# A Mamba block between two ternary FFNs: the first pass gets its own order for its last two steps, and -exp(A) moves into it

## The chip, the cores and the metric

One NeuronCore of a Trainium2 chip runs the whole program in one launch. The metric is the device time of one execution in microseconds. Matrix products run on TensorE (PE), elementwise work on VectorE (DVE), ScalarE (ACT) and GpSimd (POOL); SyncE (SP) issues nearly all DMAs. Each engine executes its instructions in program order, and semaphores tie the engines together.

## The reference

Input x is 4096 x 1024 (float32), D = 1024, 16 states, rank 64.

```
def _ffn(x, weight, bias):
    scale = mean(abs(weight))
    w_t = clip(round(weight / (scale + EPS)), -1, 1)
    return x @ (w_t * scale).T + bias

def _mamba(x, ...):
    u, z = split(x @ W_in.T, 2)
    u = silu(conv_b + sum(conv_w[:, k] * up[:, k:k + L] for k in range(4)))     # causal, 4 taps
    x_dbl = u @ W_xproj.T                                # dt_r (64), Bm (16), Cm (16)
    dt = softplus(dt_r @ W_dt.T + b_dt)
    A = -exp(A_log)
    h = exp(dt * A) * h + dt * Bm * u                     # scan over the 4096 tokens
    y = (h . Cm + u * Dskip) * silu(z)
    return y @ W_out.T

x = x + 0.5 * _ffn(_layernorm(x))
x = x + _mamba(_layernorm(x))
x = x + 0.5 * _ffn(_layernorm(x))
```

## The kernel before

There are two passes, each a block of its own: all engines meet between them, and the second pass starts when every store of the first has landed.

The first pass goes over 8 chunks of 512 tokens (T1; C1 = 8) in steps of 128 tokens (j = 0 to 3), as a pipeline of three stages that are in different chunks at the same time: the FFN stage (`f_on`: layer norm, transposes, ternary FFN, second layer norm) is in chunk i + 1, the u stage (`u_on`) in chunk i, the s stage (`s_on`) in chunk i - 1. The u stage makes the u half of W_in, 8 groups of 128 channels: a product on PE (`u_product`, 24 matmuls), a copy on ScalarE (`u_work`, tile `up`), the 4-tap convolution on VectorE (`conv`, tile `acc`), silu on ScalarE (`silu`, tile `u`). The s stage consists of 18 units, listed in `units`: one "x" (the product with W_xproj over all 8 groups of u, tile `xdbl`), one "c" (the transposed C part), eight "y" (transpose of u, times Dskip on VectorE, to scratch) and eight "d": one matmul with W_dt, then softplus as relu, abs, exp and ln on ScalarE and four passes on VectorE (`res`, `dt`), then dt * u on GpSimd (`dtu`), then two stores. Unit v of the list uses PSUM bank v % 2 of `p_s`, so each unit on PE waits until unit v - 2 has been read. exp, ln and silu each bring a table load with them when another of them ran before.

The order is written by hand: `drive` calls `step(i, par, j, f_on, u_on, s_on)` for each engine. The last two groups of four steps are those in which the FFN stage has ended: chunk 7 in the u stage beside chunk 6 in the s stage, then chunk 7 alone in the s stage. They run through the same `step` as all others, with two u products and four to five units to a step; the copy and silu of the eighth group of a chunk fall into the first step of the next.

The second pass starts on each engine with a prologue. SP issues neg_a, the four dt and two dtu loads of chunk 0 in turn, ct, b, a column of chunk 1's dt (`edge_dt`), y, xz. ScalarE makes neg_a = -exp(A_log). GpSimd multiplies `edge_dt` with neg_a (`edge_argument`), ScalarE takes the exp of it (`edge_decays`): the factors that carry the state from chunk 0 to chunk 1. Behind it GpSimd starts the products of the scan, two for each of 16 states (`times_b`, tile `dbu`), ScalarE the decays (`decays`, tile `p_da`), VectorE the scans (`scans`, tile `h`), and PE transposes each state and makes the z, output and FFN products. That goes on for 16 chunks of 256 tokens.

Of the kernel before, what the change touches and what calls it, by code (L numbers as in the profile page):

```python
# [14 lines left out]
P = 128  # L15
L, D = 4096, 1024
NS = 16
# [57 lines left out]
def first_pass(nc, sem, ins, tern, wu_all, consts, ident, split_dram, dram):  # L75
# [10 lines left out]
    with ExitStack() as ctx:  # L86
# [83 lines left out]
        dt_stored = [sem(f"dt_stored{i}") for i in range(2)]  # L170

# [48 lines left out]
        def drive(eng, step, prologue=None):  # L220
# [11 lines left out]
            for j in range(TT1):  # L232
                step(C1 - 1, (C1 - 1) % 2, j, False, True, True)
            for j in range(TT1):
                step(C1, C1 % 2, j, False, False, True)

        with nc.Block() as block:
            @block.sync
            def _(sp):
# [5 lines left out]
                         (dskip[:], ins["Dskip"].partition_broadcast(P))]  # L245
# [34 lines left out]
                def s_stores(d, j, phase):  # L280
                    for v, kind, g in s_units(j, phase, "xcy") + s_units_before(j, phase):
# [20 lines left out]

                def step(i, par, j, f_on, u_on, s_on):
# [8 lines left out]
                    if j == 0 and turned(k, f_on):  # L312
                        for b in range(2):
                            wait_alone(sp, tr_split[1][b], k)
                        for a in range(2):
                            sp.dma_start(dram["xz"][bass.ds(i * 2, 2), a].rearrange("h p n -> p h n"),
                                         xz[par][:, a].rearrange("p h k t -> p h (k t)")).then_inc(xz_stored[par], 16)
# [12 lines left out]
                drive(sp, step)  # L330
# [12 lines left out]
            def _(pool):  # L343
# [13 lines left out]

                def s_work(d, dpar, j, phase):
                    for v, kind, g in s_units_before(j, phase):
                        q = d * G + g  # L360
                        wait(pool, dt_done, q + 1)
                        wait(pool, dt_stored[g % 2], (d * (G // 2) + g // 2) * 32)
                        nc.gpsimd.tensor_tensor(dtu[g % 2], dt[g % 2][:], u[dpar][:, g, :], ALU.mult).then_inc(dtu_done, 1)  # L363
# [24 lines left out]
                drive(pool, step, prologue)  # L388

            @block.scalar  # L390
            def _(act):
# [26 lines left out]
                def s_work(d, j, phase):  # L418
                    for v, kind, g in s_units(j, phase, "xd"):
# [6 lines left out]
                        if kind == "d":  # L426
                            q = d * G + g

                            wait(act, s_full[v % 2], d * NU + v // 2 + 1)
                            wait(act, dt_done, q - 1)  # L430
                            if isinstance(d, int) and d == 0:
                                act.wait_ge(w_item_done, ITEMS)
                                for b in range(2):
                                    act.wait_ge(parts_stored[b], 16 * 4)
                            nc.scalar.activation(rel[g % 2], p_s[v % 2][:], ACT.Relu, bias=dt_b[:, g:g + 1])
                            nc.scalar.activation(ex[g % 2], p_s[v % 2][:], ACT.Abs, bias=dt_b[:, g:g + 1]
                                                 ).then_inc(s_free[v % 2], 1)
                            wait(act, s_free[v % 2], d * NU + v // 2 + 1)
                            nc.scalar.activation(ex[g % 2], ex[g % 2], ACT.Exp, scale=-1.0).then_inc(exp_done, 1)
                            wait(act, exp_done, q + 1)  # L440
                            nc.scalar.activation(lg[g % 2], ex[g % 2], ACT.Ln, bias=1.0).then_inc(ln_done, 1)
# [24 lines left out]
                def step(i, par, j, f_on, u_on, s_on):  # L466
# [1053 lines left out]
```

## Time and profile before

| | |
|---|---|
| median of 3 runs | 2877.29 us (2876.44 to 2885.26) |
| profiled execution | 2876.51 us, span of its instructions 2874.4 us |
| busy, share of the span | PE 84%, DVE 83%, ACT 71%, POOL 64% |
| first pass | to about 1083 us |
| steady part of the first pass, 500 to 600 us | PE 90.68, DVE 66.03, ACT 66.80, POOL 22.05 of 100 us busy |
| last two groups of steps | about 938 to 1082 us |

Times in the rows are microseconds from the start of the span. "Idle before" an instruction is the idle time of its engine just ahead of it, with what ended it. A busy PE isn't PE at its peak, since matmuls are pipelined. The granted clock is the share of TensorE's full speed that was granted in a stretch: 1.00 is 2.4 GHz, 0.50 is 1.2 GHz.

### The profile page before, as it was taken

The page shows a single profiled execution, that of the slowest core. Times are in us where ns is not written, and L with a number is a line of the kernel's source. Part 1 is how long each engine was busy: PE and PEld are TensorE (multiplying, and loading weights), DVE is VectorE, ACT ScalarE, POOL GpSimd, SP SyncE. Part 2 cuts the span into 40 slices and gives each one's busy share as a digit, 9 for nine tenths or more (in the row PEclk, how much of TensorE's full clock was granted, in tenths as well). Part 3 has the DMA queues.
Part 4 walks back from the last instruction along what each step waited for, and adds up shares of the span by engine and source line. Part 5 has one row for each costly group of instructions (what it writes and reads, how often), then busy time and mean ns, then how long its engine had stood idle before and what let it go on. Part 6 is the DMA issues. An engine that isn't in the chain of part 4 may idle for free.

```text
span 2874.4 us, 37734 instructions
## 1 busy us (share of the span) xinstructions
PE 2412.2 (84%) x12448; PEld 1386.4 (48%) x12448; DVE 2379.2 (83%) x3197; ACT 2044.6 (71%) x3775; POOL 1845.6 (64%) x1449
## 2 busy tenths in 40 slices
PE   3577998998998843698998998998998998998988
PEld 1233444444443313555555555555555555555554
DVE  6556667667667556999999999999999999999992
ACT  2233667667657675788888888888888888888883
POOL 1112223222222117999999999999999999999991
PEclk8788999999999866799999999999999999999999
DMA  6553333333232337657767767766767767767744
GB/s 206 176 205 139 126 107 114 115 114 122 100 133 87 112 107 247 159 131 169 169 151 169 168 155 167 171 149 169 170 148 167 170 148 170 168 147 171 171 104 101
DMA packets 200289, 429.25 MB, mean 149 GB/s; under 512 B 44512, under 2 KB 93920, under 8 KB 199840
## 3 DMA queue, kind: packets, MB, share of 16 engines
q1 hardware_dynamic: 160928, 284.23, 29.8%
q0 software_dynamic: 39168, 142.62, 26.7%
q8 instruction: 100, 1.64, 0.2%
q14 instruction: 93, 0.76, 0.1%
HBM read 190.86 MB, written 110.10 MB: 105 GB/s over the span
## 4 chain that ended last, share of the span: by engine, by line
POOL 33%; DVE 14%; PE 8%; issue 7%; ACT 0%; DMA 0%; POOLq 0%; SPq 0%; DVEq 0%; ACTq 0%
POOL dbu L1075 25%; DVE h L1294 9%; POOL y L1094 4%; PE p_g L1432 3%; DVE y L1307 3%; PE p_ht L1398 2%; POOL y L1109 1%; PE p_g L1441 1%; POOL dbu L1080 1%; PE p_g L1422 1%; POOL x L1113 1%; DVE x L1341 0%; POOL carry L1086 0%; DVE x L1331 0%; POOL small L70 0%
## 5 line engine op out<-in xcount | busy, mean ns | idle before, releaser
L1075 POOL TENSOR_TENSOR dbu<-dtu,bb 128x1024 f32<-128x1024 f32 x512 | 1268.3, 2612 | 20.3 <-DVE h L1294 20.0
L1294 DVE TENSOR_TENSOR_SCAN h<-p_da,dbu 128x512 f32<-128x512 f32 x1024 | 1187.3, 1207 | 34.7 <-POOL dbu L1080 18.1
L1168 ACT ACTIVATE p_da<-dt,neg_a 128x255 f32<-128x255 f32 x2048 | 879.6, 467 | 243.6 <-DVE h L1294 237.9
L1398 PE MATMUL p_ht<-ident,h 128*128 128x128 f32 x4096 | 564.3, 297 | 131.5 <-DVE h L1294 130.8
L1398 PEld LDWEIGHTS p_ht<-ident,h 128*128 128x128 f32 x4096 | 513.6, 154 | 208.2 <-DVE h L1294 183.3
L1307 DVE SCALAR_TENSOR_TENSOR y<-p_ht,ct,y 128x1024 f32<-128x1024 f32 x272 | 345.1, 1269 | 19.3 <-PE p_ht L1398 19.0
L714 PE MATMUL p_u<-xz,wu 128*128 128x512 f16 x1536 | 350.0, 385 | 6.8 <-DVE xz L508 6.2
L1432 PE MATMUL p_g<-wo,tokt 128*128 128x512 f16 x1536 | 352.3, 387 | 2.9 <-ACT tokt L1211 1.6
L1441 PE MATMUL p_g<-wz,xz 128*128 128x512 f16 x1536 | 344.5, 381 | 0.0
L70 POOL TENSOR_TENSOR small<-small,consts 128x1 f32<-128x1 f32 x96 | 68.8, 717 | 423.4 <-DVE small L63 423.4
L363 POOL TENSOR_TENSOR late<-dt,u 128x512 f32<-128x512 f32 x64 | 81.6, 1274 | 376.5 <-DVE dt L561 376.5
L705 PE MATMUL p_ffn<-tern,xt 128*128 128x512 f16 x1024 | 258.3, 416 | 22.8 <-DVE xt L508 22.8
L1191 ACT ACTIVATE y_part<-p_ht,ct 128x1024 f32<-128x1024 f32 x224 | 246.5, 1100 | 33.5 <-PE p_ht L1398 29.9
L714 PEld LDWEIGHTS p_u<-xz,wu 128*128 128x128 f16 x1536 | 150.3, 99 | 199.6 <-issue 29.4
L1432 PEld LDWEIGHTS p_g<-wo,tokt 128*128 128x128 f16 x1536 | 153.4, 100 | 181.2 <-issue 17.2
L1094 POOL DMA_DIRECT2D y<-y_part x224 | 201.6, 900 | 58.8 <-issue 45.3
L1422 PE MATMUL p_g<-tern,tokt 128*128 128x512 f16 x1024 | 230.9, 379 | 3.4 <-ACT tokt L1211 2.3
L1441 PEld LDWEIGHTS p_g<-wz,xz 128*128 128x128 f16 x1536 | 151.3, 99 | 168.9 <-issue 3.2
L395 ACT ACTIVATE xn<-xin,small 128x1024 f32<-128x1024 f32 x32 | 39.7, 1241 | 238.6 <-POOL small L72 238.6
L693 PE MATMUL p_tr<-ident,xn 128*128 128x128 f32 x512 | 89.9, 333 | 124.8 <-DVE xt L508 77.7
L705 PEld LDWEIGHTS p_ffn<-tern,xt 128*128 128x128 f16 x1024 | 109.6, 107 | 161.5 <-issue 64.9
L1422 PEld LDWEIGHTS p_g<-tern,tokt 128*128 128x128 f16 x1024 | 99.5, 98 | 112.9 <-ACT tokt L1211 3.1
(118 smaller groups left out, 2805.4 us busy)
## 6 DMA issues: line engine op xcount, KB each, us to landing
y<-y_part POOLq DMA_DIRECT2D x224, 512.0 KB, 5.7
bb<-b_scratch SPq DMA_DIRECT2D x128, 256.0 KB, 4.0
xin<-in_x SPq DMA_DIRECT2D x32, 512.0 KB, 5.4
x_scratch<-x SPq DMA_DIRECT2D x32, 512.0 KB, 5.2
xz_scratch<-xz SPq DMA_DIRECT2D x16, 1024.0 KB, 6.2
y_scratch<-late SPq DMA_DIRECT2D x32, 512.0 KB, 5.4
dt_scratch<-dt SPq DMA_DIRECT2D x64, 256.0 KB, 2.1
dtu_scratch<-late SPq DMA_DIRECT2D x64, 256.0 KB, 2.4
```

The lines of the kernel that those rows point to most:

```text
L705: mm = nc.tensor.matmul(p_ffn[h][:], xt[:, a, g, :], tern[:, g, h * HALF:(h + 1) * HALF], start=(g == 0 and a == 0), stop=(g == G - 1 and ...
L714: mm = nc.tensor.matmul(p_u[g % 2][:].rearrange("p (h t) -> p h t", h=2), wu[wa][:, kk, g * P:(g + 1) * P], xz[par][:, xa, :, kk, :], star ...
L1075: nc.gpsimd.tensor_tensor(state[:, 4 * f:4 * f + 4, :], dtu[k % 3][:], bb[n // NB % 2][:, n % NB:n % NB + 1, :].to_broadcast([P, G // 2, T2]),
L1094: pool.dma_start(into[:], part[part_of(c, n) % 3][:], accum_op=ALU.add).then_inc(done, 16)
L1168: ins_ = nc.scalar.activation(p_da[p % 2][:, k * T2 + 1:(k + 1) * T2], dt[m % NR][:, k, 1:], ACT.Exp, scale=neg_a[:, g, n:n + 1])
L1191: nc.scalar.activation(into[:], p_ht[1][:], ACT.Copy, scale=ct[par][:, 1, n:n + 1]).then_inc(y_added[1], 1)
L1294: nc.vector.tensor_tensor_scan(h[n % 2][:, 2 * p:2 * p + 2, :].rearrange("p g t -> p (g t)"), p_da[p % 2][:], dbu[n % 2][:, 2 * p:2 * p + ...
L1307: nc.vector.scalar_tensor_tensor(out=y[par][t][:], in0=p_ht[t][:], scalar=ct[par][:, t, n:n + 1], in1=y[par][t][:], op0=ALU.mult, op1=ALU. ...
L1398: mm = nc.tensor.transpose(p_ht[t][:, g * P:(g + 1) * P], h[n % 2][:, g, t * P:(t + 1) * P], ident[:])
L1422: mm = nc.tensor.matmul(p_g[b][:], tokt[:, a, g, :], tern[:, g, cols], start=(n == 0), stop=(n == 2 * G - 1))
L1432: mm = nc.tensor.matmul(p_g[b][:], tokt[:, ta, g, :], wo[:, wa, g, cols], start=(n == 0), stop=(n == 3 * G - 1))
L1441: mm = nc.tensor.matmul(p_g[b][:], xz[:, xa, g, t * P:(t + 1) * P], wz[:, wa, g, cols], start=(n == 0), stop=(n == 3 * G - 1))
```

## The change

In the first pass a `tail` takes the place of the last eight steps on each engine. Its first part has eight beats. A beat is one u product of chunk 7 and, behind it, the units of chunk 6 in `BEATS`; ScalarE makes in each beat the copy, the softplus and the silu, VectorE the convolution, the softplus of the beat before and then the c and y units. The last beat holds two softplus. In the second part ScalarE makes the softplus of chunk 7 in pairs: relu and abs of both, then exp of both, then ln of both, with rings of four buffers (two of them in `xin` and `xn`, which are no longer used by then). VectorE and SP follow lists of unit numbers. In all chunks the matmuls of the "x" unit wait for the silu of their own group, one after the other, instead of all for the last. neg_a is loaded with the constants of the first pass, an eighth one, and -exp is made by ScalarE at the end of chunk 0's steps. In the second pass SP issues b first and each dtu ahead of its dt's; `edge_argument` for chunk 1 stands behind the third state's products on GpSimd, `edge_decays` in the fifth state on ScalarE.

```
+        BEATS = [(0, 1), (2, 3, 4), (5, 6), (7, 8), (9, 10), (11, 12), (13, 14), (15, 16, 17)]
+        LAST, LPAR = C1 - 1, (C1 - 1) % 2
+        last_rel = rel + [xin[0][:, 0:T1], xin[0][:, T1:2 * T1]]
+        last_ex = ex + [xin[1][:, 0:T1], xin[1][:, T1:2 * T1]]
+        last_lg = lg + [xn[0][:, 0:T1], xn[0][:, T1:2 * T1]]
...
+        def softplus_ring(d, g):
+            if d == LAST:
+                return last_rel[g % 4], last_ex[g % 4], last_lg[g % 4]
+            return rel[g % 2], ex[g % 2], lg[g % 2]
...
-            for j in range(TT1):
-                step(C1 - 1, (C1 - 1) % 2, j, False, True, True)
-            for j in range(TT1):
-                step(C1, C1 % 2, j, False, False, True)
+            tail()
...
@@ first pass, block.sync
+                         (neg_a[:], ins["A_log"].rearrange("(g p) n -> p g n", p=P))]
...
+                def tail():
+                    store_xz(LAST, LPAR)
+                    for v, (kind, g) in enumerate(units):
+                        s_store(LAST - 1, v, kind, g)
+                    for v in (1, 2, 3, 7, 4, 6, 12, 8, 9, 11, 13, 17, 15, 16):
+                        s_store(LAST, v, *units[v])
...
@@ first pass, block.gpsimd
+                def tail():
+                    for d in (LAST - 1, LAST):
+                        for g in range(G):
+                            times_u(d, d % 2, g)
...
@@ first pass, block.scalar
+                def relu_abs(d, v, g):
+                    q = d * G + g
+                    into, mag, _ = softplus_ring(d, g)
+                    wait(act, s_full[v % 2], d * NU + v // 2 + 1)
+                    wait(act, dt_done, q - 3 if d == LAST and g >= 4 else q - 1)
...
+                    nc.scalar.activation(into, p_s[v % 2][:], ACT.Relu, bias=dt_b[:, g:g + 1])
+                    nc.scalar.activation(mag, p_s[v % 2][:], ACT.Abs, bias=dt_b[:, g:g + 1]).then_inc(s_free[v % 2], 1)
...
+                def tail():
...
+                    u_work(LAST - 1, G - 1)
+                    silu(LAST - 1, 1 - LPAR, G - 1)
+                    for b in range(G):
+                        u_work(LAST, b)
+                        for unit in beat_units(b, "xd"):
+                            s_unit(LAST - 1, *unit)
+                        silu(LAST, LPAR, b)
+                    s_unit(LAST, units.index(("x", 0)), "x", 0)
+                    for g in range(0, G, 2):
+                        pair = [(units.index(("d", g + k)), g + k) for k in range(2)]
+                        for v, gg in pair:
+                            relu_abs(LAST, v, gg)
+                        for v, gg in pair:
+                            softplus_exp(LAST, v, gg)
+                        for v, gg in pair:
+                            softplus_ln(LAST, gg)
...
-                    act.wait_ge(const_loaded, 16 * 7)
+                    act.wait_ge(const_loaded, 16 * 8)
...
+                    if i == 0 and j == TT1 - 1:
+                        nc.scalar.activation(neg_a[:], neg_a[:], ACT.Exp).then_inc(a_done, 1)
+                        act.wait_ge(a_done, 1)
+                        nc.scalar.mul(neg_a[:], neg_a[:], -1.0).then_inc(a_done, 1)
...
@@ first pass, block.vector
+                def tail():
...
+                    conv(LAST - 1, G - 1)
+                    s_unit(LAST - 1, 0, "y", 0)
+                    for b in range(G):
+                        conv(LAST, b)
+                        if b:
+                            for unit in beat_units(b - 1, "d"):
+                                s_unit(LAST - 1, *unit)
+                            for unit in beat_units(b, "cy"):
+                                s_unit(LAST - 1, *unit)
+                    for unit in beat_units(G - 1, "d"):
+                        s_unit(LAST - 1, *unit)
+                    for v in (0, 2, 3, 5, 7, 4, 6, 10, 12, 8, 9, 14, 11, 13, 17, 15, 16):
+                        s_unit(LAST, v, *units[v])
...
@@ first pass, block.tensor
-                            wait(pe, silu_done, d * G + G)
                             for q in range(G):
+                                wait(pe, silu_done, d * G + q + 1)
                                 mm = nc.tensor.matmul(ps[0:R + 2 * NS, :], wx[:, q, :], u[dpar][:, q, :],
...
+                def tail():
+                    turn(1, L // P - 1)
+                    s_unit(LAST - 1, 1 - LPAR, 0, "y", 0)
...
+                    for b in range(G):
+                        u_product(LAST, LPAR, b)
+                        for unit in beat_units(b, "xycd")[0 if b else 1:]:
+                            s_unit(LAST - 1, 1 - LPAR, *unit)
+                    for v, (kind, g) in enumerate(units):
+                        s_unit(LAST, LPAR, v, kind, g)
...
@@ second pass, block.sync
-                        sp.dma_start(neg_a[:], ins["A_log"].rearrange("(g p) n -> p g n", p=P)).then_inc(const_loaded, 16)
+                    load_b(0, 0)
                     for f in range(2):
+                        load_dtu(0, f)
                         load_dt(0, 2 * f)
                         load_dt(0, 2 * f + 1)
-                        load_dtu(0, f)
                     load_scan(0, 0)
-                    load_b(0, 0)
                     load_edge(1)
...
@@ second pass, block.gpsimd
-                    pool.wait_ge(a_done, 2)
                     pool.wait_ge(carry_set, 1)
-                    edge_argument(1, 1)
...
+                            if isinstance(i, int) and i == 0 and n == 2:
+                                edge_argument(1, 1)
...
@@ second pass, block.scalar
-                    act.wait_ge(const_loaded, 16)
-                    nc.scalar.activation(neg_a[:], neg_a[:], ACT.Exp).then_inc(a_done, 1)
-                    act.wait_ge(a_done, 1)
-                    nc.scalar.mul(neg_a[:], neg_a[:], -1.0).then_inc(a_done, 1)
-                    act.wait_ge(a_done, 2)
                     act.wait_ge(da_zeroed, 4)
-                    edge_decays(0, 1, 1)
...
+                            if isinstance(i, int) and i == 0 and n == 4:
+                                edge_decays(0, 1, 1)
```

## Rows read from the trace of the kernel before

**Rows 1.** Chain of waits, in order of time: start us, us, what.

```profile
1088.14 6.58 DMA edge_dt<-dt_scratch
...
1095.40 4.61 POOL dbu L1075 x2
```

**Rows 2.** Windows: length; busy us (count) of PE, PEld, DVE, ACT, POOL; granted clock; DMA.

```profile
993.00:998.00 5.00, 4.77 (x10) 1.80 (x11) 4.71 (x8) 4.94 (x7) 1.27 (x1) 0.50 0.00 2
...
1036.00:1080.00 44.00, 18.72 (x40) 7.06 (x38) 23.73 (x38) 39.94 (x48) 10.11 (x8) 0.58 0.38 132
```

**Rows 3.** Timeline of ScalarE and TensorE: start us, us, engine, line, operation [idle before].

```profile
277.05 7.08 PE L730 MATMUL p_s<-u,wx 128*96 128x512 f32 x16 [0.44 <-ACT u L416]
...
956.86 0.69 ACT L406 ACTIVATE up<-p_u,consts 128x512 f32<-128x512 f32 x1 [4.07 <-PE p_u L714]
...
981.25 0.67 ACT L406 ACTIVATE up<-p_u,consts 128x512 f32<-128x512 f32 x1
...
981.82 0.68 ACT L435 ACTIVATE late<-p_s,dt_b 128x512 f32<-128x512 f32 x1
...
982.08 5.34 PE L714 MATMUL p_u<-xz,wu 128*128 128x512 f16 x24
...
987.35 1.12 PE L743 MATMUL p_s<-xdbl,wdt 64*128 64x512 f32 x2
...
988.80 0.67 ACT L406 ACTIVATE up<-p_u,consts 128x512 f32<-128x512 f32 x1
...
1024.81 9.46 PE L730 MATMUL p_s<-u,wx 128*96 128x512 f32 x16 [9.65 <-ACT u L416]
```

**Rows 4.** Timeline of VectorE, three single passes.

```profile
900.34 0.42 DVE L552 TENSOR_SCALAR res<-late 128x512 f32<-128x512 f32 x1
...
984.17 0.75 DVE L527 SCALAR_TENSOR_TENSOR acc<-up,conv_w,acc 128x512 f32<-128x512 f32 x1
...
1012.99 1.63 DVE L554 TENSOR_TENSOR res<-late,res 128x512 f32<-128x512 f32 x1
```

**Rows 5.** Timeline of the last step, ScalarE and VectorE.

```profile
1036.65 0.69 ACT L435 ACTIVATE late<-p_s,dt_b 128x512 f32<-128x512 f32 x1 [1.76 <-PE p_s L743]
...
1041.70 0.67 ACT L435 ACTIVATE late<-p_s,dt_b 128x512 f32<-128x512 f32 x1
...
1077.81 0.69 DVE L561 TENSOR_TENSOR dt<-res,late 128x512 f32<-128x512 f32 x1
```

**Rows 6.** Groups of instructions, 937 to 1081 us: busy us, mean ns, idle before.

```profile
L441 ACT ACT_TABLE_LOAD x16 | 20.5, 1283 | 0.3
```

**Rows 7.** Timeline of SP's queue at the start of pass two.

```profile
1083.42 0.37 SPq L997 DMA_DIRECT2D neg_a<-in_A_log  x1
...
1084.93 0.43 SPq L942 DMA_DIRECT2D dtu<-dtu_scratch  x1
...
1086.36 0.43 SPq L942 DMA_DIRECT2D dtu<-dtu_scratch  x1
...
1092.53 0.61 SPq L964 DMA_DIRECT2D bb<-b_scratch  x1
```

**Rows 8.** DMA issues at 1084.9, 1086.4, 1092.5, 1083.4: count, KB, us to landing.

```profile
dtu<-dtu_scratch SPq DMA_DIRECT2D x1, 512.0 KB, 5.7
...
dtu<-dtu_scratch SPq DMA_DIRECT2D x1, 512.0 KB, 7.0
...
bb<-b_scratch SPq DMA_DIRECT2D x1, 256.0 KB, 8.0
...
neg_a<-in_A_log SPq DMA_DIRECT2D x1, 64.0 KB, 2.2
```

**Rows 9.** Line of the x product: TensorE waited for (us, times).

```profile
  ACT u L416: 16.1, 7
```

**Rows 10.** Timeline of the first loads.

```profile
14.78 4.20 SPq L275 DMA_DIRECT2D dt_b<-in_b_dt  x1
...
23.58 1.06 ACT L446 ACTIVATE half_bias<-half_bias 128x1024 f32<-128x1024 f32 x1 [15.20 <-DMA dskip<-in_Dskip]
```

More of the change, by code:

```diff
@@ L312, in step @@
                     if j == 0 and turned(k, f_on):
[L313 to L317, printed above, removed]
+                        store_xz(i, par)
                     if k == 2:
@@ L328, in step @@
                         s_stores(i - 1, j, 3)
-                drive(sp, step)
+                drive(sp, step, None, tail)
                 for b in range(2):
@@ L418, in s_work, with s_unit @@
                 def s_work(d, j, phase):
-                    for v, kind, g in s_units(j, phase, "xd"):
+                    for unit in s_units(j, phase, "xd"):
+                        s_unit(d, *unit)
+                def s_unit(d, v, kind, g):
                         if kind == "x":
@@ L426, in s_work @@
                         if kind == "d":
[L427 to L441, printed above, removed]
+                            relu_abs(d, v, g)
@@ new lines, in softplus_exp, with softplus_ln @@
+                def softplus_exp(d, v, g):
+                    mag = softplus_ring(d, g)[1]
+                    wait(act, s_free[v % 2], d * NU + v // 2 + 1)
+                    nc.scalar.activation(mag, mag, ACT.Exp, scale=-1.0).then_inc(exp_done, 1)
+                def softplus_ln(d, g):
+                    _, mag, log = softplus_ring(d, g)
+                    wait(act, exp_done, d * G + g + 1)
+                    nc.scalar.activation(log, mag, ACT.Ln, bias=1.0).then_inc(ln_done, 1)
+                def tail():
+                    for b in range(2):
+                        high(1, L // P - 1, xz[LPAR][:, 0, 1, 4 * b:4 * b + 4, P:2 * P], b)
+                    u_work(LAST - 1, G - 1)
[14 more added lines that the diff above has]
+                            softplus_ln(LAST, gg)
@@ L720, in s_work, with s_unit @@
                 def s_work(d, dpar, j, phase):
-                    for v, kind, g in s_units(j, phase):
+                    for unit in s_units(j, phase):
+                        s_unit(d, dpar, *unit)
+                def s_unit(d, dpar, v, kind, g):
                         wait(pe, s_free[v % 2], d * NU + v // 2)
@@ L775, in step, with second_pass @@
                         s_work(i - 1, 1 - par, j, 3)
-                drive(pe, step, prologue)
-def second_pass(nc, sem, ins, tern, consts, ident, split_dram, dram, out):
+                drive(pe, step, prologue, tail)
+def second_pass(nc, sem, ins, tern, consts, neg_a, ident, split_dram, dram, out):
     with ExitStack() as ctx:
```

126 lines of the change are left out of this document (78 added, 48 removed).

## Prediction

> **What bounds the kernel now.** I read the chain of work that ended last first. It can be followed back to 1083 us, where the second pass begins behind a barrier that all engines share; from there its pieces are GpSimd's products, first held by a transfer: the one for edge_dt ends at 1094.7, and the first dbu product starts at 1095.40 [rows 1]. So whatever ends the first pass sooner, or lets that product start sooner, moves everything behind it: from there GpSimd and VectorE only take turns, and nothing in the second pass is tied to an absolute time but two loads named below. Then I took the windows around the seam. From 1036 to 1080 ScalarE is busy 39.94 of 44 us, and no other engine more than 23.73; from 993 to 998 TensorE worked at a granted clock of 0.50, the lower of its two levels, behind an idle stretch [rows 2]. The timeline then gives the rhythm of the last two steps [rows 3, 4], the final one [rows 5, 6], and the first transfers of pass two [rows 7, 8]. Last come the two places where the change touches earlier work [rows 9, 10].
>
> **The next-to-last step (chunk 6's softplus beside chunk 7's u products).** Nothing differs up to the second u product, whose copy "up" on ScalarE starts at 956.86 [rows 3]. In the new order PE's first softplus product (d0) wants the bank that y1 holds, and VectorE frees it only behind the second convolution: the convolution ends 3.7 us after its copy starts (981.25 to 984.92) [rows 3, 4], y1 takes 0.7 (a 512-wide pass as that of 0.69) [rows 5], d0's matmul 1.12 [rows 3]. d0's relu so starts at 956.86 + 3.7 + 0.7 + 1.15 = 962.4. From then on every beat costs ScalarE one copy, one softplus and one silu. Such a beat stands in the old trace: from up at 981.25 to up at 988.80, 7.55 us without a wait [rows 3]. TensorE needs 5.34 for the u product, 1.12 for a softplus product [rows 3] and less than that for a y unit: it isn't the bound at full clock. VectorE needs a convolution, a y and one softplus (a pass of 0.42 and three of 0.69 [rows 4, 5], 2.6 with small gaps), 3.7 + 0.7 + 2.6 = 7.0. The copy stands 0.57 before its relu (981.25, 981.82), so the third is at 962.4 - 0.6 + 7.55 = 969.4 and the eighth at 969.4 + 5 x 7.55 = 1007.1. There two softplus follow, one per 5.04 us [rows 5]: d7's relu would start at 1012.7, but wants dt of d5, which VectorE makes behind the eighth convolution: 1007.1 + 3.7 + 2.6 = 1013.4. Relu and abs (1.3) free the bank at 1014.7; the y unit of chunk 7 takes about 1.1, as that of a softplus product, and the x product starts at 1015.8. Seven of its eight slices are ready then, and the last silu (about 1020.3, two softplus and a table load behind the copy) comes before its turn. Before, x waited 9.65 for that silu and started at 1024.81 [rows 3]: **9.0 us gained**. I keep its 9.46 us, since TensorE idles some 4 us ahead of it here too. At full clock throughout it takes 7.08, as at 277.05 in chunk 0 [rows 3]; the gain is then 11.4. If each of six beats is a microsecond slower it is 3.
>
> **The last step (softplus in pairs).** d0's relu followed x's start by 11.8 (1036.65 - 1024.81): now 1027.6. One softplus is 5.04 = two table loads of 1.283 and four activations of 0.62 [rows 5, 6]. A pair holds two loads in place of four. Pair 0: relu and abs 1.3, d1's matmul 1.15 (it wants d0's bank), relu and abs 1.3, then load, two exp, load, two ln, 4.9: its end is 1036.3, the first ln's 1035.7. Then comes a wait that I read in the code: of chunk 7 only groups 4 and up ask for dt four back, groups 2 and 3 ask for dt two back although they write other buffers. dt of group 0 is done 1.45 after its ln (two VectorE passes), 1037.2; dt of group 1 takes 2.6 more, and 0.94 again when GpSimd's product of group 0 runs beside it (a pass of 0.69 took 1.63 at 1012.99 [rows 4]): 1040.7. Pair 1 so ends at 1040.7 + 1.3 + 4.9 = 1046.9. Pair 2: 1.3 + 2.1 (d5's matmul at the lower clock) + 1.3 + 4.9, 1056.5. Pair 3: 2.5 + 4.9, 1063.9; its first ln ends 0.55 sooner. dt of groups 6 and 7 follow: 1063.35 + 1.45 + 3.55 = 1068.4. Before the last dt ended at 1078.50 [rows 5]: **10.1 us gained in all** up to here. Stores and barrier behind it are the same. Bounds: 5 (slow beats, every conflict) and 13 (x at full clock, no conflict).
>
> The Trainium skill ("ScalarE: Activation LUTs", What ACT_TABLE_LOAD costs) counts a drain of 1.38 us to each table load, 2.66 us a switch. The eight switches that the last step loses would by that be worth 21.3 us in place of 10.3. This trace disagrees: the 5.04 us of a softplus leave no room for two drains.
>
> **The start of pass two.** neg_a's load, exp and product leave it, bb's first load moves from the ninth place of SP's queue to the first, dtu ahead of dt, and the edge product leaves GpSimd's way. The first dbu product then waits for bb and dtu's first half: 0.75 MB asked for. Before, the first half of dtu landed at 1084.93 + 5.7 = 1090.6, 7.2 us behind the first issue (1083.42) with 1.06 MB asked for, and the second at 1086.36 + 7.0 = 1093.4, 9.9 behind with 2.06 MB [rows 7, 8]. Along that line 0.75 MB take 6.3, in proportion 5.1; I take 5.7: product one starts at 1089.1. Its other half wants 1.75 MB, 9.1 us, 1092.5, and ends at 1094.9. Before, the pair ended at 1095.40 + 4.61 = 1100.0 [rows 1]: **5.1 us gained**. The third product wants bb's second load, which landed at 1092.53 + 8.0 = 1100.5 [rows 7, 8] and comes 0.4 sooner without neg_a's issue: 1100.1, while GpSimd reaches it at 1099.9. So the gain can hardly pass 7, and 3 is left if the loads land by 1.75 MB at the old pace of the queue. The edge product and its exp, 128 elements each, now stand behind GpSimd's third product and in ScalarE's fifth turn, where both engines wait for VectorE's scans; uncovered I estimate them, from passes of 512 that take 0.6 to 0.7, at under 1 together.
>
> **The x product of the other chunks.** Its wait for all eight silus becomes one for each slice. Before, TensorE stood 16.1 us in seven such waits [rows 9], 9.65 of them in the last chunk: 6.4 in six chunks. TensorE is the busiest engine of those steps, but other waits stand behind: between 0 and 6.4, I take **2.5**.
>
> **What it costs.** neg_a is now an eighth constant, and half_bias and the first ternary weights wait for all of them; ScalarE stood 15.2 us on dskip, the last [rows 10]. The load took 2.2 us alone with its 64 KB in 64-byte runs [rows 8]; behind dskip I add 1.0 to the first ffn product. Bounds 0.4 and 4.2: dt_b, as many small runs, held SP's queue for 4.2 [rows 10]. Exp and product of neg_a end chunk 0 on ScalarE: a table load of 1.283 and two short passes, about 2, and silu needs its table again, another 1.283, which the slices of x cover now. ScalarE is busy for less than TensorE in these steps; I take 0.3, from 0 to 2. The added waits on TensorE cost at most a few tenths.
>
> **Sum.** 10.1 + 5.1 + 2.5 - 1.0 - 0.3 = 16.4 us. The profiled execution took 2876.51, its span 2874.4; that makes 2860.1. The median of the runs is 2877.29, 0.8 above it, one of three being high; I say 2860.5.
>
> **Rivals.**
> - *The seam is bound by its bytes.* bb and both dtu land no sooner than before, or the third product gives the gain back behind bb's second load. For it: the queue delivers 2 MB in 10 us whatever the order. Against: the first product waited for the tenth load in line. 5.1 goes: 2865.2. Chance 0.13.
> - *The last two steps hardly move.* Late dt's and y's bank make each beat 8.5 and each pair a softplus of 10, as before. For it: four engines hand on two banks. Against: the beat of 7.55 stands in the trace. 8 goes: 2868.1. Chance 0.12.
> - *More comes out.* x at full clock 2.4, no conflict on VectorE 1, the seam 7, all of the 6.4: 26: 2851. Chance 0.08. That table loads hold ScalarE for longer than their row, which by the page above gives 11 more and 2849, has 0.02.
> - *No change.* The first two together leave 3.3, 2873; with neg_a's load at its 4.2, 2876. Chance 0.06.
> - *Slower, by TensorE's clock.* If its gaps in every beat bring it to the lower level and hold it there, as from 993 to 998 [rows 2], a u product doubles to 10.7 and a beat becomes 10.7 + 3 = 13.7: six beats lose 37, the x product 4, and the time is about 2900. It is slower than before from 2.7 us lost a beat. Against: the x product at 1024.81, behind 9.65 us of idling, took 9.46 against 7.08 at full clock, so the clock came back within it [rows 3]. Chance 0.04.
>
> **How the numbers follow.** The forecast (12 to 20 us, 2856 to 2865) has 0.55. A measurement of this kernel tells about 0.3% from no change, 8.6 us. Faster: the forecast, the seam and both larger cases, 0.78, and half of the second rival, 0.06: 0.84. Same: the other half and the no-change case, 0.12. Slower 0.04. The range for eight in ten, 2852 to 2871, leaves out the no-change and the slower case and half of the larger ones, 0.15, and the edges of the others.
>
> **What would show it.** In the new profile: copies "up" of chunk 7 about 7.5 apart from the third on; the x product of chunk 7 starting 9 before its old time with no wait for silu; four pairs with eight table loads fewer in the last step, the second pair holding two waits of about one and two us; the first dbu product some 6 us behind the start of pass two, and at the third a short wait for bb; ternary weights about 1 us later. I am wrong if the beats are far above 7.6 (the clock, or VectorE behind), if dbu starts later than 9 us behind the barrier, or if the time at the start of chunk 6 has moved by more than 6.

## The result, and the profile of the changed kernel

The changed kernel takes 2860.53 us (median of 4 runs, 2858.44 to 2861.37), beside 2877.23 for the kernel before (2876.44 to 2885.26): a ratio of 0.9935, 95% interval 0.9916 to 0.9953. I had forecast 2860.5, in a range of 2852 to 2871. The profiled span went from 2874.4 to 2859.4 us, 15.0 less, and all of it is there at the first scan of pass two: that starts at 1085.25 in place of 1100.31, and both kernels then need 1774.1 us to the end. That these two agree so well is in part chance: from the first scan to the end the ten other profiles below need 1771.8 to 1783.3 us.

Four fences show the rows of the changed kernel that answer to those shown ahead of the prediction. First the timeline of ScalarE and TensorE (to [rows 3, 5, 10]; in this kernel L442 is the copy "up", L483 the relu of a softplus, L452 silu, L831 the x product):

```profile
24.49 1.06 ACT L519 ACTIVATE half_bias<-half_bias 128x1024 f32<-128x1024 f32 x1 [16.34 <-DMA neg_a<-in_A_log]
...
280.98 7.03 PE L831 MATMUL p_s<-u,wx 128*96 128x512 f32 x16
...
954.69 0.69 ACT L442 ACTIVATE up<-p_u,consts 128x512 f32<-128x512 f32 x1 [4.07 <-PE p_u L813]
...
959.04 1.20 PE L844 MATMUL p_s<-xdbl,wdt 64*128 64x512 f32 x2 [3.61 <-DVE late L625]
...
960.17 6.92 PE L813 MATMUL p_u<-xz,wu 128*128 128x512 f16 x24
960.27 0.69 ACT L483 ACTIVATE late<-p_s,dt_b 128x512 f32<-128x512 f32 x1 [4.89 <-PE p_s L844]
...
967.27 0.67 ACT L442 ACTIVATE up<-p_u,consts 128x512 f32<-128x512 f32 x1
...
1006.74 0.67 ACT L442 ACTIVATE up<-p_u,consts 128x512 f32<-128x512 f32 x1
...
1013.09 0.69 ACT L483 ACTIVATE late<-p_s,dt_b 128x512 f32<-128x512 f32 x1 [0.63 <-DVE dt L642]
...
1015.32 8.36 PE L831 MATMUL p_s<-u,wx 128*96 128x512 f32 x16
...
1019.55 0.63 ACT L452 ACTIVATE u<-acc 128x512 f32<-128x512 f32 x1
...
1026.06 0.69 ACT L483 ACTIVATE late<-p_s,dt_b 128x512 f32<-128x512 f32 x1 [1.75 <-PE p_s L844]
```

The constants come later and chunk 0's x product starts at 280.98, 3.9 us behind its old 277.05; yet at the copy of chunk 7's second u product (954.69, old 956.86) the kernel is 2.2 us ahead. I measure the last two steps from that copy. The x product of chunk 7 starts 4.2 us ahead of the last silu (1019.55) and doesn't wait.

The rest of the last step on ScalarE and VectorE (to [rows 4, 5]):

```profile
1035.89 0.69 ACT L483 ACTIVATE xin<-p_s,dt_b 128x512 f32<-128x512 f32 x1 [1.02 <-issue]
...
1039.91 0.69 ACT L483 ACTIVATE xin<-p_s,dt_b 128x512 f32<-128x512 f32 x1 [2.75 <-DVE dt L642]
...
1064.56 1.63 DVE L635 TENSOR_TENSOR res<-xin,res 128x512 f32<-128x512 f32 x1
...
1067.02 0.69 DVE L642 TENSOR_TENSOR dt<-res,xin 128x512 f32<-128x512 f32 x1
```

Windows (to [rows 2], same columns): TensorE's granted clock is 1.00 late in the beats (991 to 1005 too), but 0.77 in the u product behind the stretch of 3.61 us without work. In the last step, from its first relu (1026.06) to behind its last ln, ScalarE is busy 29.25 us, where it had been busy 39.94. The step is hardly shorter for it (41.65 us from the first relu to the end of the last dt, 41.85 before): what the eight table loads gave went into ScalarE's waits and into VectorE's work on two groups behind the last ln (4.9 us from its end to that of the last dt, 1.5 before).

```profile
960.20:967.00 6.80, 6.80 (x26) 2.85 (x26) 0.00 (x0) 6.64 (x8) 0.00 (x0) 0.77 0.23 68
...
993.00:998.00 5.00, 5.00 (x24) 2.19 (x23) 4.79 (x10) 4.92 (x6) 0.52 (x1) 1.00 0.03 11
...
1026.00:1064.50 38.50, 18.94 (x39) 7.51 (x38) 25.14 (x35) 29.25 (x40) 8.67 (x7) 0.53 0.37 128
```

The start of pass two, SP's queue, GpSimd and VectorE (to [rows 1, 7]):

```profile
1072.64 0.34 SPq L1075 DMA_DIRECT2D bb<-b_scratch  x1
...
1079.10 2.34 POOL L1182 TENSOR_TENSOR dbu<-dtu,bb 128x1024 f32<-128x1024 f32 x1 [6.26 <-DMA dtu<-dtu_scratch]
...
1082.59 2.34 POOL L1182 TENSOR_TENSOR dbu<-dtu,bb 128x1024 f32<-128x1024 f32 x1 [1.15 <-DMA dtu<-dtu_scratch]
...
1085.25 4.57 DVE L1399 TENSOR_TENSOR_SCAN h<-p_da,dbu 128x512 f32<-128x512 f32 x4 [12.13 <-POOL dbu L1187]
...
1090.99 4.66 POOL L1182 TENSOR_TENSOR dbu<-dtu,bb 128x1024 f32<-128x1024 f32 x2 [0.89 <-DMA bb<-b_scratch]
```

From the first load to the first scan it now takes 12.61 us; before, 16.89 (1083.42 to 1100.31).

### The profile page after: what moved, and what is told of

Its sections match the earlier page's. It is cut to its first block, busy times and chain, and to the rows that moved or that the text cites. A ratio compares the mean times of both kernels' runs of the same rounds, so it can differ in the third digit from the quotient of the medians.

```text
span 2859.4 us, 37731 instructions
## 1 busy us (share of the span) xinstructions
PE 2412.9 (84%) x12448; PEld 1388.7 (49%) x12448; DVE 2383.8 (83%) x3197; ACT 2040.1 (71%) x3771; POOL 1845.7 (65%) x1449
## 3 DMA queue, kind: packets, MB, share of 16 engines
q8 instruction: 100, 1.64, 0.2%
## 4 chain that ended last, share of the span: by engine, by line
DVE 25%; POOL 16%; PE 13%; issue 6%; DMA 1%; ACT 1%; POOLq 0%; SPq 0%; DVEq 0%; ACTq 0%
DVE h L1399 16%; POOL dbu L1182 13%; PE p_g L1537 6%; DVE y L1412 6%; PE p_ht L1503 4%; PE p_g L1546 2%; POOL y L1201 2%; DVE x L1446 1%; POOL y L1216 1%; DVE x L1436 1%; PE p_g L1527 1%; DVE q L1425 1%; DVE small L55 1%; POOL dbu L1187 1%; DMA y<-y_part 0%
```

## The experiments

Ten kernels ran, all but the last with five rounds beside the kernel before. The runs of one kernel lie up to 19 us apart here (2850.44 to 2869.27 in "dt four back"), so most verdicts come from places in the profiles, one profile for each kernel. In the table A is the time at which chunk 0's x product starts, and the others are stretches: B, from there to chunk 6's x product; C, from the second copy "up" of chunk 7 to the end of the last dt; D, from pass two's first load to its first scan.

| kernel | ratio to before (95%) | A | B | C | D |
|---|---|---|---|---|---|
| before | | 277.05 | 667.56 | 121.64 | 16.89 |
| changed | 0.9935 (0.9916 to 0.9953) | 280.98 | 661.47 | 113.02 | 12.61 |
| neg_a apart | 0.9930 (0.9917 to 0.9943) | 277.46 | 667.55 | 112.34 | 12.35 |
| x waits for all | 0.9978 (0.9969 to 0.9986) | 281.74 | 667.91 | 118.24 | 12.32 |
| dt four back | 0.9922 (0.9903 to 0.9941) | 281.21 | 664.25 | 108.32 | 12.39 |
| y ahead in beat 2 | 0.9920 (0.9908 to 0.9933) | 281.14 | 663.95 | 108.93 | 12.33 |
| softplus singly | 0.9923 (0.9907 to 0.9938) | 280.48 | 657.06 | 112.72 | 12.20 |
| old order, slices | 0.9930 (0.9918 to 0.9942) | 281.15 | 661.17 | 113.23 | 12.81 |
| old start of pass two | 0.9928 (0.9915 to 0.9941) | 282.39 | 657.77 | 112.36 | 16.27 |
| the best | 0.9891 (0.9878 to 0.9904) | 279.22 | 660.79 | 104.87 | 12.25 |
| before, slices | 0.9942 (0.9923 to 0.9961) | 279.59 | 663.42 | 113.20 | 17.47 |
| dtu ahead, gated | one run | 280.51 | 657.69 | 112.34 | 11.60 |

**neg_a apart from the constants.**

```diff
-                          (neg_a[:], ins["A_log"].rearrange("(g p) n -> p g n", p=P))]
...
+                    if k == 6:
...
+                            sp.dma_start(neg_a[:], ins["A_log"].rearrange("(g p) n -> p g n", p=P)).then_inc(a_loaded, 16)
...
-                    act.wait_ge(const_loaded, 16 * 8)
+                    act.wait_ge(const_loaded, 16 * 7)
```

> The changed kernel with one thing different: neg_a is no longer among the constants that half_bias and the first ternary weights wait for; SyncE asks for it behind the sixth block of x, and only the exp in chunk 0 waits for it. Theory: the eighth constant is what delays the whole of chunk 0, the 0.91 us at half_bias growing to 3.9 us by the x product of chunk 0 (277.05 before, 280.98 changed). Then that product starts at 277 to 277.5 here, and since nothing between it and the end is tied to an absolute time, the whole kernel takes 3 to 4 us less than the changed one, about 2857. Rival: only the 0.9 us at half_bias belongs to the load, and the rest of the 3.9 is the way in which chunk 0 falls into step from run to run, or the exp of neg_a at its end: the x product starts at about 280, and the time is 2859.5 to 2860.5.

Chunk 0's x product starts at 277.46, 3.5 us sooner, as the theory says:

```profile
23.82 1.06 ACT L521 ACTIVATE half_bias<-half_bias 128x1024 f32<-128x1024 f32 x1 [15.80 <-DMA dskip<-in_Dskip]
...
277.46 7.03 PE L834 MATMUL p_s<-u,wx 128*96 128x512 f32 x16
```

But the time did not show it (0.9930 beside 0.9935). In this profile the lead over the changed kernel shrinks from one x product to the next (3.5, 2.1, 1.3 us); the fourth starts 0.9 behind (611.65 beside 610.76), and from the fifth on it is some 2.5 behind. TensorE waits longer there for VectorE's y ("late"). From 285 to 935 us these are its waits, the sum of each, its times and the longest; first this kernel, then the changed one:

```profile
PE p_s L839 <- DVE late L628: 19.7, 7, 3.9
PE p_s L847 <- DVE late L628: 7.3, 6, 2.3
```

```profile
PE p_s L836 <- DVE late L625: 15.6, 7, 3.9
...
PE p_s L844 <- DVE late L625: 2.2, 5, 0.9
```

The two sum to 27.0 against 17.8 us, and from profile to profile of the same code there they go from 12.8 to 22.3; stretch B goes with them (657.06 and 664.25). So the load's price at chunk 0 is shown: 280.48 to 282.39 in eight profiles with it, 277.05 to 279.59 in four without, 2.9 us between the means. At the x product of chunk 6 no price is left: among the kernels whose x waits slice by slice, the three without the load start it at 942.7 in the mean (940.01 to 945.01), the seven with it at 941.6 (937.54 to 945.46). That any of it reaches the end is not shown.

**The x product waits for all eight silus again.**

```diff
+                            wait(pe, silu_done, d * G + G)
                             for q in range(G):
-                                wait(pe, silu_done, d * G + q + 1)
```

> The changed kernel with one thing put back: the x product waits for all eight silus of its chunk again, instead of one for each slice. Theory: the wait for each slice is worth the 6.1 us that the profile gains between 281 and 942 us (I had predicted 2.5), and in chunk 7 the x product, which starts at 1015.32 with the last silu at 1019.55, would start 4.2 us later: together 10 us, about 2870.5, with TensorE standing some 16 us in waits for silu at the x product in chunks 0 to 6 or at least 6. Rival 1, the size that I predicted: 2.5 and 4.2, about 2867. Rival 2: other waits take over in chunks 0 to 6, and only chunk 7's 4.2 us show: 2864.7, with the copy of chunk 7's second u product at about 954.7 as in the changed kernel.

The theory holds: 0.9978 (0.9969 to 0.9986), some 12 us more than the changed kernel's ratio, and the two intervals lie apart. B is back at 667.91; by itself that would prove little, since it was 667.55 in the neg_a kernel above, which waits for each slice. C is 5.2 us longer (theory 4.2), because the x product waits and is slow behind the wait. In the chunks before, TensorE's waits for silu there sum to 4.4 us (9.2 less 4.80), less than the 6 that I expected. Its group over the whole kernel, changed and here, and then the last of its units here:

```profile
L831 PE MATMUL p_s<-u,wx 128*96 128x512 f32 x128 | 57.6, 603 | 0.0
```

```profile
L831 PE MATMUL p_s<-u,wx 128*96 128x512 f32 x128 | 59.0, 616 | 9.2 <-ACT u L452 9.2
...
1026.69 9.57 PE L831 MATMUL p_s<-u,wx 128*96 128x512 f32 x16 [4.80 <-ACT u L452]
```

**Groups 2 and 3 ask for dt four back.**

```diff
-                    wait(act, dt_done, q - 3 if d == LAST and g >= 4 else q - 1)
+                    wait(act, dt_done, q - 3 if d == LAST and g >= 2 else q - 1)
```

> The changed kernel with one thing different: groups 2 and 3 of chunk 7 ask for dt four back, as groups 4 to 7 do, in place of two back. Theory: the two waits of the second pair in the last step (1.02 and 2.75 us on ScalarE before the relus of groups 2 and 3) are this request and nothing else; without it the pair starts behind the bank alone, and the last dt ends 2.5 to 3.8 us sooner, 2857 to 2858 in all. Rival: VectorE's passes, slowed to 1.64 us beside GpSimd's products, are the bound of the pairs: dt of groups 2 to 5 comes later relative to its logarithm, the waits turn up again before groups 4 to 7, and the last dt ends less than 1 us sooner, 2860.

The second pair starts without a wait and, from its first relu (1037.08) to the next pair's (1044.31), takes 7.23 us:

```profile
1037.08 0.67 ACT L483 ACTIVATE xin<-p_s,dt_b 128x512 f32<-128x512 f32 x1
...
1044.31 0.67 ACT L483 ACTIVATE late<-p_s,dt_b 128x512 f32<-128x512 f32 x1
...
1065.33 0.69 DVE L642 TENSOR_TENSOR dt<-res,xin 128x512 f32<-128x512 f32 x1
```

C is 108.32: 4.7 us less than in the changed kernel's profile, 4.0 less than in the neg_a kernel's, whose tail is the same code. That is more than the 2.5 to 3.8 expected. The rival falls; the request alone was the wait.

**y ahead of the convolution in the second beat.**

```diff
+                        if b == 1:
+                            for unit in beat_units(b, "cy"):
+                                s_unit(LAST - 1, *unit)
...
-                        if b:
+                        if b > 1:
```

> The changed kernel with one thing different: in the second beat VectorE makes y and takes up the copy's unit ahead of that beat's convolution and not behind it, so that the bank for the first softplus product comes free about 3.7 us sooner. Theory: TensorE's idle of 3.61 us there goes, with it the slow u product behind it (6.92 in place of 5.3 us), and the first relu starts up to 3.7 us sooner; the later beats keep their 7.55 us, so the last dt ends 3 to 4 us sooner, 2856.5 to 2857.5. Rival: the convolution now comes later by the same amount, and silu, VectorE or the third u product wait for it: the copies up from the third on stand where they stood (967.3, 975.6), and the time is 2860 to 2861.

```profile
957.34 0.69 ACT L442 ACTIVATE up<-p_u,consts 128x512 f32<-128x512 f32 x1 [4.07 <-PE p_u L816]
...
958.52 1.12 PE L847 MATMUL p_s<-xdbl,wdt 64*128 64x512 f32 x2 [0.45 <-DVE late L625]
...
959.57 5.35 PE L816 MATMUL p_u<-xz,wu 128*128 128x512 f16 x24
...
966.68 0.67 ACT L442 ACTIVATE up<-p_u,consts 128x512 f32<-128x512 f32 x1
```

TensorE's wait falls from 3.61 to 0.45 us, the u product behind it takes 5.35 in place of 6.92, and the next copy stands 9.34 behind the second instead of 12.58. C is 108.93, 3.4 to 4.1 less. The theory holds.

**Softplus of the last step one by one.**

```diff
-                            relu_abs(LAST, v, gg)
-                        for v, gg in pair:
-                            softplus_exp(LAST, v, gg)
-                        for v, gg in pair:
-                            softplus_ln(LAST, gg)
+                            s_unit(LAST, v, "d", gg)
```

> The changed kernel with one thing put back: the last step makes chunk 7's softplus one group after the other again, with four table loads' worth of switches per two groups, while the beats of the step ahead of it and the wait for each slice of x stay. Theory: pairing as built is worth almost nothing, since the profile of the changed kernel has 41.65 us from the first relu of the last step (1026.06) to the end of the last dt (1067.71), and the old step of eight single ones had 41.85 (1036.65 to 1078.50): what the eight saved table loads of 1.28 give is spent in waits for dt (1.02 and 2.75) and for the bank (1.36 and 2.16 a pair). So the stretch is 41.5 to 42.5 us here and the time within 1 us of the changed kernel's. Rival: the waits come from elsewhere (VectorE and GpSimd side by side) and stay with single ones, so the saved loads count in full: 46 to 52 us, and the time 5 to 10 us above the changed kernel's.

```profile
1020.64 0.69 ACT L483 ACTIVATE late<-p_s,dt_b 128x512 f32<-128x512 f32 x1 [1.76 <-PE p_s L840]
...
1061.81 0.69 DVE L638 TENSOR_TENSOR dt<-res,xin 128x512 f32<-128x512 f32 x1
```

From the first relu to the end of the last dt it takes 41.86 us, with pairs 41.65. As built, pairing gave 0.2 us, as the theory says.

**The old order of the last two steps, with the wait for each slice.**

```diff
-            if d == LAST:
+            if d is None:
...
-            tail()
+            for j in range(TT1):
+                step(C1 - 1, (C1 - 1) % 2, j, False, True, True)
+            for j in range(TT1):
+                step(C1, C1 % 2, j, False, False, True)
...
-                    wait(act, dt_done, q - 3 if d == LAST and g >= 4 else q - 1)
+                    wait(act, dt_done, q - 1)
```

> The changed kernel with the last two steps in the order of before (no beats, no pairs, ring of two), but with the x product's wait for each slice, the neg_a of the first pass and the new start of pass two. Rival, which is how my prediction counted it: the order is what gained; then the stretch from the copy of the second u product to the end of the last dt is 121 us as before (956.86 to 1078.50, 121.64) where the changed kernel has 113.02 (954.69 to 1067.71), and the time is 8 to 9 us above the changed kernel's. Theory, after the run with the old wait: the wait for each slice alone takes most of the x product from behind the last silu (it starts at about 1015 in the old order too and ends a slice behind the silu of 1024.0), so the first relu of the last step starts at about 1028 in place of 1036.65; the stretch is 113 to 116, and the time 0 to 3 us above the changed kernel's.

```profile
954.57 0.69 ACT L445 ACTIVATE up<-p_u,consts 128x512 f32<-128x512 f32 x1 [4.07 <-PE p_u L816]
...
1014.52 9.03 PE L834 MATMUL p_s<-u,wx 128*96 128x512 f32 x16 [1.19 <-DVE late L628]
...
1067.11 0.69 DVE L645 TENSOR_TENSOR dt<-res,late 128x512 f32<-128x512 f32 x1
```

C is 113.23 beside 113.02. The way in which my prediction counted it falls: beats and pairs together are worth 0.2 us once x waits slice by slice.

**The old start of pass two, neg_a still made in the first pass.**

```diff
                 def prologue():
-                    load_b(0, 0)
                     for f in range(2):
-                        load_dtu(0, f)
                         load_dt(0, 2 * f)
                         load_dt(0, 2 * f + 1)
+                        load_dtu(0, f)
                     load_scan(0, 0)
+                    load_b(0, 0)
...
+                    edge_argument(1, 1)
...
+                    edge_decays(0, 1, 1)
```

> The changed kernel with the start of the second pass as before, but for neg_a, which the first pass still makes: bb's first load behind dt and dtu again, edge argument and edge decays in the prologue again. Theory: order is what gained there; from the first load of pass two to the first scan the old kernel has 16.89 us (1083.42 to 1100.31), the changed one 12.61 (1072.64 to 1085.25), and here it is 15.8 to 16.6 (neg_a's own issue of 0.4 us stays away), so the time is 3 to 4 us above the changed kernel's. Rival: neg_a's load, exp and product held that start and the order is worth nothing: 12.6 to 13.6, and the time is that of the changed kernel.

```profile
1069.69 0.82 SPq L1061 DMA_DIRECT2D dt<-dt_scratch  x2
...
1080.53 0.51 POOL L1166 TENSOR_TENSOR carry_factor<-edge_dt,neg_a 128x128 f32<-128x128 f32 x1 [10.64 <-DMA edge_dt<-dt_scratch]
...
1085.96 4.57 DVE L1397 TENSOR_TENSOR_SCAN h<-p_da,dbu 128x512 f32<-128x512 f32 x4 [15.79 <-POOL dbu L1188]
```

D is 16.27 in place of 12.61, 3.7 us, as the theory says. The rest of the 4.3, 0.6, would be neg_a's own part, but the two profiles with the old start and neg_a in it lie as far apart (16.89 and 17.47). The product ahead of the first dbu waited for edge_dt, the ninth load in the queue. How much bb's place, dtu's place and the edge product each give was not taken apart. The ratio of the times (0.9928) can't tell 3 us.

**The best.** The edits of the first, third and fourth kernels, and in pass two:

```diff
-                    for f in range(2):
-                        load_dtu(0, f)
-                        load_dt(0, 2 * f)
-                        load_dt(0, 2 * f + 1)
+                    load_dtu(0, 0)
+                    load_dt(0, 0)
+                    load_dtu(0, 1)
+                    for p in range(1, 4):
+                        load_dt(0, p)
+                    load_b(0, NB)
```

> The changed kernel with what the first four runs point to, together: neg_a's load away from the constants (its lead of 3.5 us at the x product of chunk 0 was gone by chunk 3 when tried alone), groups 2 and 3 of chunk 7 asking for dt four back (-4.0 us in the last step), the second beat's y ahead of its convolution (-3.3 to -3.5 us from the second copy to the eighth); and one new part, pass two's loads in the order bb, dtu's first half, one dt, dtu's second half, with bb's second load next to the rest of dt and not behind the first product, against the waits of 1.15 and 0.89 us before the second half product and the third product. Theory: the gains add, 7.4 us in the first pass and 1 to 2 in the seam, and 0 to 3.5 from neg_a: 8.5 to 13 us below the changed kernel, about 0.9895 of the kernel before. Rival: they share one bound (TensorE at its lower clock in the beats, or VectorE beside GpSimd in the last step), and together give no more than the larger of them, 4 us, 0.992 of the kernel before.

```profile
952.26 0.69 ACT L444 ACTIVATE up<-p_u,consts 128x512 f32<-128x512 f32 x1 [4.07 <-PE p_u L819]
...
1056.44 0.69 DVE L645 TENSOR_TENSOR dt<-res,xin 128x512 f32<-128x512 f32 x1
...
1062.07 0.34 SPq L1081 DMA_DIRECT2D bb<-b_scratch  x1
...
1074.32 4.57 DVE L1408 TENSOR_TENSOR_SCAN h<-p_da,dbu 128x512 f32<-128x512 f32 x4 [11.78 <-POOL dbu L1196]
```

2851.82 us, 0.9891 (0.9878 to 0.9904) of the kernel before: faster than both (the changed kernel's interval is 0.9916 to 0.9953). C is 104.87, 8.2 us under the changed kernel: the two gains of the first pass add. The new load order gave nothing that can be told from the scatter, where I expected 1 to 2 us: D is 12.25, and 12.20 to 12.81 in the seven profiles with the changed kernel's order.

**The kernel before with the wait for each slice alone.**

```diff
-                            wait(pe, silu_done, d * G + G)
                             for q in range(G):
+                                wait(pe, silu_done, d * G + q + 1)
```

> The kernel before with one part of the change alone: the x product waits for one silu at each slice instead of all eight ahead of the first. Everything else is as before (order of the last two steps, neg_a in the second pass, its start). Theory, after the run with the old order (113.2 us from the second copy to the end of the last dt, against 121.6 before and 113.0 in the changed kernel): this wait is nearly all that the first pass gained. Then that stretch is 113 to 114 us here, the x product of chunk 7 starts some 10 us sooner relative to the second copy (60 us behind it, 68 before), the time is 11 to 13 us below the kernel before, and 4 to 5 us of what the whole change gives are missing, the seam's. Rival: wait and order need each other, and alone it gives the 3 to 4 us of chunks 0 to 6 and at most half of the last step's: 5 to 8 us below.

```profile
955.26 0.69 ACT L406 ACTIVATE up<-p_u,consts 128x512 f32<-128x512 f32 x1 [4.07 <-PE p_u L714]
...
1015.20 9.02 PE L730 MATMUL p_s<-u,wx 128*96 128x512 f32 x16 [1.18 <-DVE late L544]
...
1067.77 0.69 DVE L561 TENSOR_TENSOR dt<-res,late 128x512 f32<-128x512 f32 x1
```

C is 113.20, and x starts 59.9 us behind the second copy (68.0 before): both as the theory says. 0.9942 (0.9923 to 0.9961) is 16.7 us by its middle, more than the 11 to 13 expected, which lie at the lower end of the interval (11.2).

**Nothing asked for behind dtu until its first half has landed.**

```diff
                     for f in range(2):
                         load_dtu(0, f)
-                        load_dt(0, 2 * f)
-                        load_dt(0, 2 * f + 1)
+                    sp.wait_ge(dtu_loaded[0], 16)
+                    for p in range(4):
+                        load_dt(0, p)
```

> The changed kernel with one thing different at the start of pass two: bb and both halves of dtu are asked for, and nothing else until dtu's first half has landed. Theory: what made the first product later than predicted (6.1 to 6.7 us behind the first load in the profiles of this start, 5.7 predicted) is the bytes asked for behind it, which share the same engines; then the first half lands at least 0.6 us sooner, 5.0 to 5.7, and the second no later than now (9.5 to 10.1). Rival: the half's own way is what it takes, with bb ahead of it; then the first product starts at 6.0 to 6.7 as it did, and only dt and the factors come later.

```profile
1067.70 0.34 SPq L1075 DMA_DIRECT2D bb<-b_scratch  x1
...
1073.89 4.63 POOL L1183 TENSOR_TENSOR dbu<-dtu,bb 128x1024 f32<-128x1024 f32 x2 [5.99 <-DMA dtu<-dtu_scratch]
...
1079.30 6.80 DVE L1400 TENSOR_TENSOR_SCAN h<-p_da,dbu 128x512 f32<-128x512 f32 x6 [11.12 <-ACT p_da L1272]
...
1087.70 4.66 POOL L1183 TENSOR_TENSOR dbu<-dtu,bb 128x1024 f32<-128x1024 f32 x2 [4.00 <-DMA bb<-b_scratch]
```

The first product starts 6.19 us behind the first load, within the 6.1 to 6.7 of the ungated starts: the rival holds for the first half. The second half no longer makes GpSimd wait; with it in time, the first scan waits for p_da, whose dt comes later, and still starts 1.0 us sooner than in the changed kernel (D 11.60). But the third product then waits 4.00 us for bb's second load (0.89 in the changed kernel), and from the first scan to the end this one run needs 1783.3 us, the most of all profiles. So how early the first scan starts does not alone tell what a start is worth; how much of the 9 us more than in the changed kernel is due to that wait is open.

## Why the prediction was right, and where it was not

The number was right; one of its causes was not, and two of its terms were mis-sized against each other. That the median meets the forecast within 0.1 us is luck: errors of 0.8 to 3.6 us in the terms nearly cancel, and runs of one kernel lie up to 19 us apart.

- **The last two steps: size right, cause wrong.** From the second copy to the end of the last dt I forecast 10.1 us less, and 8.6 came. Single steps came out as worked out: the first relu 5.58 us behind the second copy (5.54 predicted), the third copy 12.58 behind it (12.5), two of the five beats between the third and the eighth copy 7.56 us long (7.55; the other three took 8.0 to 8.3), d7's relu waiting for dt, x starting 60.6 behind the copy (58.9). But the step "x waited 9.65 for that silu and started at 1024.81: 9.0 us gained" stands in the part on the new order, and needed no new order. The four corners of C show it: old order and old wait 121.64, old wait alone replaced 113.20, new order with the old wait 118.24, both 113.02. The order gives 3.4 us to a kernel whose x waits for all silus, and 0.2 to one whose x does not: they buy the same idle time. Only without the two waits of its own that it brought does the order give more than the wait for each slice: C is 104.87 in the best kernel, 8.3 us under the 113.20. I counted x's wait in chunk 7 under beats, and took the wait for each slice as a matter of the other chunks.
- **Beats.** The eighth copy stands 52.05 us behind the second, where 50.2 was worked out, because two u products took 6.92 and 6.8 us behind idle stretches of 3.61 and 1.34, instead of 5.34. The fall of the clock that I had put at 0.04 for a lasting one was there in these places (granted 0.77 and 0.78 over the two products) and did not stay (1.00 from 991 to 1005). x itself took 8.36, under the 9.46 that I kept.
- **Pairs.** 1.1 us predicted for the last step, 0.2 measured. The wait that I read in the code, groups 2 and 3 asking for dt two back, was there (1.02 and 2.75 us; 0.9 and 2.2 by the times worked out), and without it C falls by at least 4.0. So pairing is worth some 4 us (C 108.32 with it, 112.72 with single ones), and one index in the wait held it back.
- **x waits of chunks 0 to 6: mis-sized.** 2.5 us taken, bounds 0 to 6.4; 6.1 in this profile. Over ten profiles with the wait for each slice B averages 661.5, against 667.7 for the two with the old wait: 6.2, with a scatter of 657 to 668 that reaches up to the two. That the other waits did not take it up rests on whole times: of the 12 us that the old wait costs the changed kernel, C shows 5.2, and of the 16.7 that the slices give the kernel before, C shows 8.4. The rest, some 7 to 8 us with an uncertainty of several, is left for these chunks.
- **neg_a's load: mis-sized.** 1.0 taken, bounds 0.4 to 4.2. It is 0.9 at half_bias, as I worked out (0.6 between the means of the profiles with the load and without), and grows to 3.9 by chunk 0's x product (2.9 between the means). What makes it grow I have not tested; at chunk 6 it no longer shows. I priced only the first wait; the exp in chunk 0 can't be told apart from the scatter. This error and the last nearly cancel: 2.2 us gained at the second copy, 1.2 predicted.
- **The start of pass two.** 5.1 predicted, 4.3 measured. The first product starts 6.46 us behind the start (5.7), the second half 9.95 (9.1), and the third product has its short wait (0.89). Both of my values were too low, the first taken between the two readings of [rows 7, 8], the second on their line; that bytes asked for later slow the first half is not what the gated run shows (6.19). GpSimd's edge product takes 0.52 in its new place.
- **Sum.** 2.2 + 8.6 + 4.3 = 15.1, the span's 15.0; 16.4 was worked out.

## What to carry to other kernels

Before an order is rewritten by hand around a wait, ask whether the wait asks for more than its first reader needs: splitting one wait over the eight slices gave the old kernel, in its last two steps, what the new order and the split gave together. Price two edits that aim at the same idle time jointly, and take each away alone, since a sum over parts credits whichever is written down first. When a ring is widened, look at every index that still counts by the old width: here one condition held back 4 us.

## What the runs showed of the hardware

- A table load less gave 1.42 us where nothing else waited: a pair took 7.23 us (the second pair of "dt four back"), two single ones 10.08 (2 x 5.04), and two loads lie between them: half of 2.85. The load's own row is 1.283.
- One and the same code takes 657 to 664 us over six chunks, at a granted clock of 0.94 to 0.95 in all profiles (285 to 935 us); the difference goes with TensorE's waits for VectorE's y (12.8 to 22.3 us). What sets VectorE's phase stays open.
- A VectorE pass of 0.69 us took 1.63 to 1.64 where it began 0.4 us behind the start of a GpSimd product of 1.5 us: four times in the changed kernel's last step, and at 1012.99 in the kernel before.
